# A decoder layer on eight cores: block 1's norm and query product moved ahead of the first softmax tile, and weights and x laid out by partition

### What does this kernel compute?

```python
# x, ctx: [64, 64, 256]; retention with 16 heads of 16, cross attention with 32 heads of 8 over 8 key groups
x = layernorm(x + retention(x))
x = layernorm(x + cross_attention(x, ctx))
x = layernorm(x + ffn(x))

def retention(X):
    Q, K, V = xpos(X @ W_Q), xpos_inverse(X @ W_K), X @ W_V        # per head
    Y = ((Q @ K.T) * decay) @ V                                    # per head
    Yn = group_norm(Y) * gn_weight + gn_bias                       # per head of 16
    G = X @ W_G
    return (G * sigmoid(G) * Yn) @ W_O

def cross_attention(q, k):
    s = (q @ Wq.T) @ (k @ Wk.T).T / sqrt(8)                        # per head, 4 heads share a key group
    return (softmax(s) @ (k @ Wv.T)) @ Wfc.T + bfc

def ffn(x):
    ternary = lambda w: sign(w) * (abs(w) >= 0.7 * mean(abs(w)))
    return gelu(x @ ternary(w1).T + b1) @ ternary(w2).T + b2       # 256 -> 1024 -> 256
```

### What does the change do?

TensorE's list: block 1's transposes and query product go ahead of the second scores, one `weight_means` for both weights stands in for two, `x2_transposes(0)` goes behind the last shift transposes, `prob_values(1, 1)` ahead of the feed-forward of block 0, and `cross_out(1)` between its halves. ScalarE's list: `cross_keys` and `cross_values_spread` are cut in two, so that norms can stand between their halves, and `weight_signs` and `weight_sizes` move back. VectorE's list follows. In DRAM, each weight and x are laid out so that what a partition gets lies in one piece.

```diff
 # TensorE
             ctx_keys(1)
-            weight_means(0)
             variances(1)
             ret_out(0)
             value_spread()
             ret_out(1)
             x1_transposes(0)
             cross_queries(0)
+            x1_transposes(1)
             cross_scores(0, 0)
+            cross_queries(1)
             shift_transposes(0, 0, 0)
             shift_transposes(0, 0, 1)
-            x1_transposes(1)
             cross_scores(0, 1)
             shift_transposes(0, 0, 2)
             shift_transposes(0, 0, 3)
-            cross_queries(1)
             prob_values(0, 0)
             shift_transposes(0, 1, 0)
             shift_transposes(0, 1, 1)
-            weight_means(1)
+            weight_means()
             cross_scores(1, 0)
...
             shift_transposes(1, 1, 1)
-            x2_transposes(0)
             shift_transposes(1, 1, 2)
             shift_transposes(1, 1, 3)
+            x2_transposes(0)
+            prob_values(1, 1)
             feed_forward(0, 0)
             feed_forward(0, 1)
-            prob_values(1, 1)
+            cross_out(1)
             feed_forward(0, 2)
             feed_forward(0, 3)
-            cross_out(1)
             hidden_out(0, 0)
 # ScalarE
-            weight_signs(0)
             squares(0)
             eng.preload_act_table_set("natural_log_exp_and_others")
-            cross_keys(0)
+            cross_keys(0, 0)
+            cross_keys(0, 1)
             cross_values()
-            weight_sizes(0)
+            weight_signs(0)
             head_logs(0)
             head_rstd(0)
             squares(1)
-            cross_keys(1)
+            cross_keys(1, 0)
             head_logs(1)
             head_rstd(1)
-            cross_values_spread()
+            cross_keys(1, 1)
+            cross_values_spread(0)
             norm_rstd(0, 1)
+            cross_values_spread(1)
             high_part("x1T", 0)
+            norm_rstd(1, 1)
             cross_queries(0)
-            norm_rstd(1, 1)
+            high_part("x1T", 1)
             weight_signs(1)
+            cross_queries(1)
             exponent(0, 0, 0)
             exponent(0, 0, 1)
-            high_part("x1T", 1)
+            weight_sizes(0)
             exponent(0, 0, 2)
             exponent(0, 0, 3)
             weight_sizes(1)
-            cross_queries(1)
...
             norm_rstd(0, 2)
-            high_part("x2T", 0)
             exponent(1, 1, 2)
             exponent(1, 1, 3)
+            high_part("x2T", 0)
 # VectorE
-            thresholds(0)
             norm_sum(0, 1, 0)
             norm_stats(0, 1, 0)
+            normed(1)
             norm_sum(0, 1, 1)
             norm_stats(0, 1, 1)
             norm_moments(0, 1, 0)
             norm_moments(0, 1, 1)
-            normed(1)
             norm_apply(0, 1, 0)
             norm_apply(0, 1, 1)
-            low_part("x1T", 0)
             norm_sum(1, 1, 0)
             norm_sum(1, 1, 1)
+            low_part("x1T", 0)
...
             norm_apply(1, 1, 1)
+            low_part("x1T", 1)
             softmax_max(0, 0, 0)
...
             softmax_shift(0, 0, 1)
-            low_part("x1T", 1)
-            ternary(0, 0)
             softmax_max(0, 1, 0)
...
             softmax_shift(0, 1, 1)
-            ternary(0, 1)
             normalize(0, 0)
-            thresholds(1)
+            thresholds()
+            ternary(0, 0)
             softmax_max(1, 0, 0)
...
             normalize(0, 1)
+            ternary(0, 1)
             softmax_max(1, 1, 0)
...
             normalize(1, 0)
+            ternary(1, 0)
             low_part("x2T", 0)
-            ternary(1, 0)
-            ternary(1, 1)
             last_inverse()
             normalize(1, 1)
+            ternary(1, 1)
...
+            norm_moments(0, 3, 0)
+            norm_moments(0, 3, 1)
+            norm_eps(0, 3)
             second_high(0)
             second_low(0)
             second_high(1)
-            norm_moments(0, 3, 0)
             second_low(1)
             second_high(2)
             second_low(2)
             second_high(3)
-            norm_moments(0, 3, 1)
-            norm_eps(0, 3)
             second_low(3)
 # layout in DRAM, the same for every weight
-            chunks = "(k p) n -> p k n"
+            chunks = "p (k n) -> p k n"
-    x_blocks = x.rearrange("(n t p) c -> n p t c", p=P, t=TP)
+    x_blocks = x.rearrange("n p (t c) -> n p t c", t=TP)
+    def by_partition(w):
+        w = _np.asarray(w)
+        return w.reshape(-1, P, w.shape[1]).transpose(1, 0, 2).reshape(P, -1)
-        "wo": _np.asarray(L0_attn_W_O),
+        "wo": by_partition(L0_attn_W_O),
```

More of the change, by code:

```diff
@@ L190, in build @@
         turn_bank, mix_bank, row_bank = banks[0], banks[1][1], banks[1][0]
-        mean_bank = [big[:, 3, 0, 0:1], row_bank[:, 0, 0:1]]
         key_bank = [banks[0][0], big[:, 1, :, :]]
@@ L225, in load @@
                 eng.dma_start(o, a).then_inc(S[name], 16)
-            chunks = "(k p) n -> p k n"
+            chunks = "p (k n) -> p k n"
             load(xT_in[0][:, :, :], xt[0], "xT0_in")
-            load(qk_raw[:, WK, :, :], wqk[WK].rearrange(chunks, p=P), "kw_in")
+            load(qk_raw[:, WK, :, :], wqk[WK].rearrange(chunks, k=KC), "kw_in")
             load(xT_in[1][:, :, :], xt[1], "xT1_in")
@@ L232, in _ @@
             load(centre[:, :], c_centre, "centre_in")
-            load(v_raw[:, :, :], wvt.rearrange(chunks, p=P), "v_in")
+            load(v_raw[:, :, :], wvt.rearrange(chunks, k=KC), "v_in")
             load(small[:, :], c_small, "small_in")
-            load(g_raw[:, :, :], wg.rearrange(chunks, p=P), "g_in")
+            load(g_raw[:, :, :], wg.rearrange(chunks, k=KC), "g_in")
             load(decay[:, :, :].rearrange("p r q -> p (r q)"), c_decay, "decay_in")
@@ L241, in _ @@
             load(cT_in[1][:, :, :], ct[1], "c1_in")
-            load(xq_raw[:, :, :], xwq.rearrange(chunks, p=P), "xq_in")
-            load(kv_raw, xwkv.rearrange("w (k p) n -> p w k n", p=P), "kv_in")
-            load(w1_raw.rearrange("p (k n) -> p k n", k=KC), w1.rearrange(chunks, p=P), "w1_in")
+            load(xq_raw[:, :, :], xwq.rearrange(chunks, k=KC), "xq_in")
+            load(kv_raw, xwkv.rearrange("p (w k n) -> p w k n", w=2, k=KC), "kv_in")
+            load(w1_raw.rearrange("p (k n) -> p k n", k=KC), w1.rearrange(chunks, k=KC), "w1_in")
             load(ident[:, :], c_ident, "ident_in")
-            load(wo_sb[:, :, :], wo.rearrange(chunks, p=P), "wo_in")
+            load(wo_sb[:, :, :], wo.rearrange(chunks, k=KC), "wo_in")
             load(x_in[0][:, :, :], x_blocks[0, :, :, :], "x0_in")
@@ L250, in _ @@
             eng.wait_ge(S["r"], 2)
-            load(w2_raw.rearrange("p (k n) -> p k n", k=FC), w2.rearrange(chunks, p=P), "w2_in")
+            load(w2_raw.rearrange("p (k n) -> p k n", k=FC), w2.rearrange(chunks, k=FC), "w2_in")
             load(ones[:, :, :].rearrange("p a b -> p (a b)"), c_ones, "ones_in")
-            load(wfc_sb[:, :, :], xwfc.rearrange(chunks, p=P), "wfc_in")
+            load(wfc_sb[:, :, :], xwfc.rearrange(chunks, k=KC), "wfc_in")
             load(b1_sb[:, :], b1, "b1_in")
@@ L398, in ctx_values, with weight_means @@
                 mm.then_inc(S["vx_ps"], 1)
-            def weight_means(k):
+            def weight_means():
                 eng.wait_ge(S["w_zero"], 1)
[L403 to L408, removed]
+                eng.wait_ge(S["w_abs"], 2)
+                done(eng, "qx", 1)
+                eng.matmul(row_bank[:, 0, 0:2], all_mean[:, :], abs_sum[:, :], start=True, stop=True)\
                    .then_inc(S["w_abs_all"], 1)
@@ L414, in value_spread @@
                 done(eng, "vx_sb", 0)
-                done(eng, "w_thr", 0)
+                tile_done(eng, "rm", 1, 1)
                 for s in range(2):
@@ L447, in cross_scores @@
                     done(eng, "kx_sb", 1)
-                    eng.wait_ge(S["vbd"], 1)
+                    eng.wait_ge(S["vbd"], 2)
                 else:
@@ L504, in cross_out @@
                 if n == 0:
-                    done(eng, "w_thr", 1)
+                    done(eng, "w_thr", 0)
                 else:
@@ L708, in head_rstd, with cross_keys @@
                 eng.activation(y_rstd[n][:, :, :], y_rstd[n][:, :, :], ACT.Exp, scale=-0.5).then_inc(S["vr"], 1)
-            def cross_keys(n):
+            def cross_keys(n, half):
                 done(eng, "kx_ps", n)
                 done(eng, "av", n)
-                for j in range(XJ):
+                for j in (2 * half, 2 * half + 1):
                     mm = eng.activation(kx[n][:, :, :, j, :],
@@ L717, in cross_keys @@
                                         ACT.Copy, scale=small[:, j:j + 1])
-                mm.then_inc(S["kx_sb"], 1)
+                if half == 1:
+                    mm.then_inc(S["kx_sb"], 1)
             def cross_values():
@@ L722, in cross_values, with cross_values_spread @@
                 copy(vx[:, :], row_bank[:, 0, :]).then_inc(S["vx_sb"], 1)
```

(40 more changed lines are left out.)

### What does the profiler show before the change?

One profiled execution on the slowest core, in us unless ns is written; L12 is line 12 of the kernel. 1 busy time (PEld: TensorE's weight loads), 2 busy tenths in 40 slices (PEclk: granted clock), 3 DMA queues, 4 the chain that ended last, 5 costly groups with the idle time before them and its releaser, 6 DMA issues.

```text
span 109.6 us, 3103 instructions; the slowest of 8 cores (105.6 to 109.6 us)
## 1 busy us (share of the span) xinstructions
PE 83.5 (76%) x1316; PEld 72.6 (66%) x1316; DVE 79.0 (72%) x131; ACT 58.6 (53%) x106; POOL 30.9 (28%) x38
## 2 busy tenths in 40 slices
PE   0069979999999936645799968993799865999900
PEld 0069969998967825525399767873699754999800
DVE  3948999964914773779999499699666287469781
ACT  4242275999999983183248635507696802056000
POOL 8600380699960005040000000000009038200340
PEclk9999999999999999999558999999999998599985
DMA  0998899700089100000000000000000000000022
GB/s 21 239 233 277 249 307 326 276 24 0 6 230 318 46 6 0 0 0 0 6 0 0 6 0 6 0 6 0 0 6 0 6 0 0 0 0 0 0 96 96
DMA packets 7324, 7.63 MB, mean 70 GB/s; under 512 B 1680, under 2 KB 6416, under 8 KB 7312
## 3 DMA queue, kind: packets, MB, share of 16 engines
q1 hardware_dynamic: 7040, 7.19, 21.4%
q10 hardware_dynamic: 272, 0.26, 0.9%
HBM read 6.92 MB, written 0.52 MB: 68 GB/s over the span
## 4 chain that ended last, share of the span: by engine, by line
PE 54%; DVE 25%; issue 5%; ACT 5%; DMA 5%; POOL 2%; POOLq 1%; DVEq 0%; ACTq 0%
PE pair L290 8%; PE pair L424 6%; PE big L290 6%; PE big L455 5%; PE big L277 5%; PE pair L277 5%; DMA heads_a<-in_wqk 5%; DVE heads_a L993 4%; DVE e_max L982 4%; PE pair L471 4%; PE pair L547 3%; PE pair L490 3%; PE pair L496 2%; PE big L344 2%; PE pair L375 2%
## 5 line engine op out<-in xcount | busy, mean ns | idle before, releaser
L747 ACT ACTIVATE heads_b<-pair 128x512 f32<-128x512 f32 x16 | 8.7, 591 | 7.8 <-PE pair L471 7.8
L1179 POOL TENSOR_TENSOR w_lo<-q_par,w_hi 128x512 fp32r<-128x512 f32 x2 | 2.6, 1291 | 32.8 <-ACT w_hi L625 32.7
L471 PE MATMUL pair<-ident,heads_a 128*128 128x128 f32 x64 | 9.5, 297 | 2.7 <-issue 2.7
L982 DVE TENSOR_REDUCE e_max<-big 128x16 f32<-128x1024 f32 x8 | 9.7, 1216 | 2.2 <-PE big L455 2.1
L471 PEld LDWEIGHTS pair<-ident,heads_a 128*128 128x128 f32 x64 | 7.6, 151 | 5.2 <-issue 5.2
L993 DVE TENSOR_TENSOR heads_a<-big,e_max 128x1024 f32<-128x1024 f32 x8 | 9.8, 1224 | 0.3
L547 PE MATMUL pair<-w2q,w_lo 128*128 128x256 f32 x32 | 9.6, 326 | 0.1
L547 PE MATMUL pair<-w2q,w_hi 128*128 128x256 f32 x32 | 9.1, 313 | 0.0
L290 PE MATMUL big<-T_hi,w_hi 128*128 128x256 f32 x8 | 2.5, 410 | 6.5 <-ACT w_hi L625 6.5
L547 PEld LDWEIGHTS pair<-w2q,w_lo 128*128 128x128 f32 x32 | 7.0, 219 | 0.4 <-DVE w_lo L1034 0.3
L277 PE MATMUL big<-T_lo,w1q 128*128 128x256 f32 x32 | 6.8, 295 | 0.5 <-DVE T_lo L876 0.5
(11 more groups left out here) (152 smaller groups left out, 245.6 us busy)
## 6 DMA issues: line engine op xcount, KB each, us to landing
w_raw<-in_w SPq DMA_DIRECT2D x2, 1024.0 KB, 8.5
xT_in<-in_xt SPq DMA_DIRECT2D x2, 256.0 KB, 5.0
decay<-in_c_decay SPq DMA_DIRECT2D x1, 512.0 KB, 8.3
cT_in<-in_ct SPq DMA_DIRECT2D x2, 256.0 KB, 6.2
x_in<-in_x SPq DMA_DIRECT2D x2, 256.0 KB, 8.4
out<-x_b SPq DMA_DIRECT2D x4, 128.0 KB, 1.8
heads_a<-in_wqk ACTq DMA_DIRECT2D x1, 256.0 KB, 4.9
heads_a<-in_wqk SPq DMA_DIRECT2D x1, 256.0 KB, 5.9
```

Source lines behind the costliest of these rows:

```text
L471: mm = eng.transpose(turn_bank[r % 2][:, q // 2, q % 2 * P:(q % 2 + 1) * P], flat[:, (4 * r + q) * P:(4 * r + q + 1) * P], ident[:, :])
L747: eng.activation(pT[i % 2][:, r, :, :, :].rearrange("p a b c -> p (a b c)"), turn_bank[r % 2].rearrange("p a b -> p (a b)"), ACT.Exp, scal ...
L982: eng.tensor_reduce(e_max[n][:, heads], score_rows(half), AX.X, ALU.max).then_inc(S["xm"], 1)
```

### How fast was the old version?

| | before |
|---|---|
| median of 3 runs | 112.18 us (110.19 to 112.28) |
| the profiled execution's own time | 111.59 us |
| its span, slowest core (core 4) | 109.6 us |
| spans of the 8 cores | 105.6 to 109.6 us |
| busy: PE, PEld, DVE, ACT, POOL | 83.5, 72.6, 79.0, 58.6, 30.9 us |
| mean granted TensorE clock, core 4 | 0.938 |
| share of the chain that ended last: PE, DVE, ACT, DMA | 54%, 25%, 5%, 5% |
| DMA packets; of these under 2 KB | 7324; 6416 |
| issue to landing: first weight (`heads_a<-in_wqk`), transposed x (`xT_in`) | 4.9 us, 5.0 us |

### What was predicted before the run?

A chain handing over between TensorE, VectorE and ScalarE, no engine full, was taken as the bound; 0.5 + 1.2 + 1.5 + 0.8 + 0.2 = 4.2 us off 112.18 us gave 108.0 us, range 105.0 to 111.8 us.

### Did it help?

Change in run time: -5.5%.

The changed kernel takes 105.46 us in the median, beside 110.82 us for the kernel before on the same chip. The ratio is 0.945, with a 95% interval of 0.930 to 0.960. On a second chip it was 105.68 beside 111.94 us, a ratio of 0.950 (0.936 to 0.964). The change makes the kernel about 5% faster: the medians lie 5.4 us apart, and 6.3 us on the second chip. The forecast was 108.0 us, a gain of 4.2 us from 112.18 us: the right side, and too small.

A forecast was written before the change was run, and what follows sets the result against it.

The forecast's parts named there:

- The feed-forward work itself must still be done, so 1.5 us of that reach the end.: End of the attention: second fully connected product 2.5 us earlier, past two feed-forward quarters (2.11 us); 1.5 us counted.
- The clock at the hidden product: Hidden product, 3.31 us for 16 products: if the shorter gap ahead keeps the clock full, 0.8 us come back.
- The softmax: Block 1's query product moved into TensorE's idle time behind the first scores frees 2.2 us; net 1.2 us.
- The norm before the cross attention: Two key copies behind block 1's exponential: second output product about 1 us earlier, block 0's statistics 1.4 us later; 0.5 us.
- The layout: Weight loads: packets halved; first weight takes 4.9 us to land, transposed x already in one piece 5.0 us; 0.2 us.
- The forecast's other side: VectorE's ternary products delay third and fourth tiles and x2 low part by up to 1.3 us each: 113 us; slower 0.07.

### Why was the prediction right in direction and too small?

The main cause of the measured outcome is the new order at the end of the attention: `prob_values(1, 1)` ahead of the feed-forward of block 0 and `cross_out(1)`, block 1's fully connected product, between its halves, together with `x2_transposes(0)`, the high part of x2 and the ternary products that give way to them. These moves ran only as one group. Put into the kernel before by itself the group took the time from 111.94 to 107.85 us (ratio 0.972, 0.955 to 0.989), and with it taken out of the changed kernel 109.46 us were measured, against 105.46 and 105.68 with it. It works twice. It brings block 1's fully connected product 2.9 us sooner (12.1 to 12.2 us behind block 0's, in place of 15.1 us), and it keeps TensorE's clock at full for the hidden product, the 16 matmuls of `hidden_out(0, 1)` (1.92 us, where most cores took 2.8 to 3.3 us).

Distances in what follows are between starts on one core's chain: of the retention's output products of block 0 and 1, and of the fully connected products of block 0 and 1. The softmax stretch goes from the second output product to the first fully connected one.

**The step that failed: "The feed-forward work itself must still be done, so 1.5 us of that reach the end."** The forecast had block 1's fully connected product come 2.5 us sooner and let 1.5 us of that count. It came 2.9 us sooner, and all of it reached the end: at full clock 22.6 to 22.7 us follow that product with the new order alone, and 22.5 to 22.6 us in the old order with TensorE's waits filled by matmuls that nobody reads. The work that was moved behind the product costs nothing there, because TensorE was waiting. Behind the product stands block 1's norm, a chain on VectorE and GpSimd before the transposes can start. The first row is the busy time between the end of the product and those transposes, the second that of the hidden product behind them, in the kernel before (the columns give the length of the stretch, the busy time of each engine with its number of instructions, then the granted clock):

```profile
core 4: us, PE busy (x) PEld busy (x) DVE busy (x) ACT busy (x) POOL busy (x), PEclk, DMA share, GB/s
87.44:92.11 4.67, 2.33 (x19) 1.89 (x18) 3.99 (x11) 0.00 (x0) 2.46 (x3) 1.00 0.00 0
92.54:95.85 3.31, 3.31 (x18) 3.31 (x17) 1.23 (x3) 0.60 (x1) 1.40 (x2) 0.50 0.00 0
```

and in the changed kernel:

```profile
core 1: us, PE busy (x) PEld busy (x) DVE busy (x) ACT busy (x) POOL busy (x), PEclk, DMA share, GB/s
81.73:86.53 4.80, 4.26 (x34) 3.81 (x33) 4.02 (x11) 2.83 (x6) 4.10 (x5) 1.00 0.01 3
86.97:88.89 1.92, 1.92 (x19) 1.92 (x18) 1.13 (x3) 0.60 (x1) 1.41 (x2) 1.00 0.00 0
```

The first stretch is about as long (4.80 against 4.67 us), but TensorE works 4.26 us of it and not 2.33: the two feed-forward quarters, 2.1 us, fill its wait. That wait stood in the trace before, as 2.04 us of idle time ahead of the first transposes and 0.30 us ahead of the last. 1.0 of 2.5 us was discounted for work that had an idle engine waiting for it.

**The clock at the hidden product: right in mechanism, 0.8 us forecast, 1.4 us measured on the six cores where it had fallen, 1.0 us on the mean of all eight.** In the kernel before, the stretch from the second fully connected product to the end took 22.5 us on the two cores whose hidden product ran at full clock and 23.6 to 24.1 us on the other six, 23.9 on their mean. The forecast had the clock come back if the gap ahead of the product got shorter; TensorE's idle time there went from 2.3 to 0.5 us. What TensorE did before the clock fell is in the stretch above: 2.33 us of work in 4.67. That alone does not decide it: one of the two cores that kept the clock had 2.34 us of work in 4.66 us there. With its waits filled, the old order too had 22.5 to 22.6 us there on all cores. In all, the hidden product ran at full clock on 32 of 32 profiled cores with the new order and on 4 of 24 with the old order and its wait left as it was. The Trainium skill, in "TensorE: Matmul & The Clock Gate", section "Why this matters for your kernels", counsels against long idle gaps between bursts of matmuls, since the clock drops to half after them. By the direction of that rule the trace agrees: on six of eight cores 0.50 was granted behind the wait, of which 2.04 us were idle in one piece, and 1.00 on all eight where the wait was filled.

**The softmax: 1.2 us forecast for the query product's place; at full clock the place is worth little, and its effect on the clock is not settled.** The forecast moved block 1's query product from behind the second scores into TensorE's idle time behind the first. With the clock full in both, the softmax stretch takes 27.6 us in the old order (waits filled) and 27.9 us in the new one. That comparison holds block 1's earlier norm too, of which more below; it leaves no 1.2 us for the place. With the low clock in part of it, it takes 28.2 to 29.9 us in the kernel before and 29.1 to 29.3 in the changed one. The new order puts 1.7 us of query product into TensorE's wait behind the first scores. Busy time from 46 to 54 us (columns as above), slowest core of the kernel before:

```profile
46.00:50.00 4.00, 1.13 (x33) 0.60 (x32) 2.78 (x4) 2.78 (x4) 1.41 (x2) 1.00 0.00 0
50.00:54.00 4.00, 2.84 (x36) 2.25 (x44) 3.81 (x5) 1.68 (x3) 0.00 (x0) 0.70 0.01 4
```

and of the changed kernel:

```profile
46.00:50.00 4.00, 3.09 (x47) 2.19 (x46) 2.95 (x3) 2.94 (x4) 1.42 (x2) 1.00 0.02 4
50.00:54.00 4.00, 2.43 (x43) 1.86 (x44) 2.60 (x4) 3.06 (x5) 0.00 (x0) 1.00 0.00 0
```

TensorE was busy 1.13 of 4 us and then ran at a mean of 0.70; with 3.09 of 4 us it stayed at 1.00. On 8 of 16 cores in two executions of the changed kernel it fell all the same, and cost 1.3 us there. It fell behind a later wait, the 1.4 us that TensorE stands idle ahead of the second scores, as on this core (columns as above):

```profile
core 6: us, PE busy (x) PEld busy (x) DVE busy (x) ACT busy (x) POOL busy (x), PEclk, DMA share, GB/s
49.13:51.13 2.00, 0.67 (x7) 0.43 (x4) 1.86 (x2) 1.73 (x3) 0.00 (x0) 0.94 0.00 0
51.13:53.13 2.00, 1.96 (x33) 0.99 (x33) 0.00 (x0) 1.25 (x2) 0.00 (x0) 0.50 0.00 0
```

And the old order can keep its clock there too: with only the layout changed, four of eight cores did, at 27.6 us, and the mean of all eight was 28.3 us, no longer than in the changed kernel's first execution. So part of the clock's gain in the softmax may be chance. The forecast took a product that ran slowly for a product at a bad place. With this group put back alone the kernel took 106.06 us, which is not told apart from 105.46; its softmax stretch was 29.4 us on the mean of the cores, against 28.3 and 28.9 us in two executions of the changed kernel.

**The norm before the cross attention: 0.5 us forecast, 0.9 to 1.2 us found in the traces.** Two key copies moved behind block 1's exponential, and the norm product moved ahead of block 0's second sum, take the distance between the output products from 4.56 to 3.32 us on all cores; every kernel that ran without these moves has 4.4 to 4.6 us. The delay of block 0's statistics was counted as if it all stood on the path. The first softmax tile did start 8.0 us behind the second output product in place of 7.4, and at full clock 0.3 us of the 1.24 us are gone by the end of the softmax. This part was not run by itself, and at full clock it can't be separated from the query product's place; the two together are 0.9 us. The forecast's terms for the norm and the softmax, 1.7 us in all, came near the 1.2 to 1.9 us that the traces give for both with the clock's part; that the numbers are close is luck, as the softmax's share was forecast for another reason.

**The layout: 0.2 us forecast, nothing that can be measured.** Alone it took 111.88 us beside 111.80, ratio 0.997 (0.992 to 1.002), in which 0.2 us would not be seen. The forecast's reason held: the transposed x, which lay in one piece before, landed no faster than the first weight (5.0 and 4.9 us on the slowest core). The Trainium skill, in "DMA: Bandwidth & Descriptors", section "Specifications", puts the least transfer for full line rate at 512 bytes. The weights' rows already had 1 KB or more here, so by that rule longer pieces bring nothing, and the trace agrees: the first weight landed in 4.45 us with half as many packets and in 4.4 us before, on the median of the cores.

**Not forecast: the tail.** VectorE takes block 0's last norm moments ahead of `second_high` now. With that, 22.0 to 22.2 us follow the second fully connected product, in place of 22.5 at full clock. With the end order alone it was 22.6 to 22.7 us, so some 0.5 us belong to other parts of the change; these moves are the only ones there that are left, but they were not run alone.

The sum at the measured sizes, clock terms as means of the cores, is 2.9 (order at the end), 1.0 (clock at the hidden product), 0.9 (norm and query product at full clock), 0.5 (tail) and 0.3 to 1.0 us (clock in the softmax stretch: 28.9 us before, of which 1.3 above full clock, and 28.3 and 28.9 us in two executions of the changed kernel, of which 0.3 and 1.0). That is 5.6 to 6.3 us, against 5.4 to 6.3 us between the medians. Two thirds to three quarters of it are order and the rest clock. The last term is the weakest, as the old order with the new layout had 28.3 us as well; without it the sum is 5.3 us. The forecast's other side, that VectorE's ternary products ahead of the third and fourth tiles would turn it into a loss, did not come: the third tile starts 20.8 us behind the second output product on the slowest core, 22.7 before.

### What carries over to other kernels?

Before you discount a gain because the work "must still be done", look at the engine's idle time behind the new place: here the 2.1 us that moved into a norm's wait were free. On TensorE the move was paid twice, since the wait that it filled had, on most cores, also cost the clock of what follows it. To find how much of a gain is clock and how much is order, fill the waits of the old order with matmuls that nobody reads, and compare distances between fixed marks on all cores, not whole times: here they told a 0.3 us effect apart where whole times had intervals of one to three per cent. And take more than one execution before you put a change of the clock down to an order: one execution of the changed kernel kept it in the softmax on six cores, the next on two.

### What did the runs show of the hardware?

- 36 superfluous matmuls made a kernel of 111.8 us 2.5 us faster (109.27 us), with TensorE's busy time 84.4 us against 83.5, by taking away two stretches at 1.2 GHz.
- Two cores of one program and one execution can differ in the clock on the same instructions: in the changed kernel 27.9 us on six cores and 29.2 us on two for the same stretch, and two and six in another execution. In the kernel before, a wait with 2.04 us of idle time in one piece was followed by a fall to 0.50 on six cores and by 1.00 on two.
- A third fewer DMA packets of the same bytes (4764 for 7324) changed neither the time (ratio 0.997, 0.992 to 1.002) nor the landing of the first weight (medians of the cores 4.45 and 4.4 us) by anything that could be measured.
